# Combine stage of a graph layer: second layer norm's mean folded into a centred weight, output row's low part taken from PSUM by VectorE

### What is the reference?

```python
def _layernorm(x, axis=-1, eps=1e-05):
    m = jnp.mean(x, axis=axis, keepdims=True)
    v = jnp.var(x, axis=axis, keepdims=True)
    return (x - m) / jnp.sqrt(v + eps)
...
xn = _layernorm(x, axis=-1)
x = x + gnn(xn, edge_attr_64, edge_index, ...) + mix(xn[None], ...)[0]
x = x + (_layernorm(x, axis=-1) @ ffn_weight.T + ffn_bias)
```

### What does the change do?

The weight of the ffn loses the mean of each of its rows during setup, so that the product no longer depends on the mean of its input. In `combine`, ScalarE then only scales (`Copy` with `rs`); `nm` and `sh` are gone, and `ve` is computed by VectorE, after `nrm` is reduced. ScalarE's copy `oF` is gone, and the low part of the output row is computed by VectorE from PSUM as the last operation of its step; TensorE writes the next row to that PSUM tile only once this is done.

```diff
@@ setup, VectorE and TensorE
                 dve.wait_ge(weights_in, 16 * len(loads))
+                nc.vector.tensor_reduce(ffn_mean[:], ffn_nat[:], AX_X, ALU.add).then_inc(ffn_centred, 1)
+                dve.wait_ge(ffn_centred, 1)
+                nc.vector.tensor_scalar(ffn_less[:], ffn_mean[:], -1.0 / D, None, ALU.mult).then_inc(ffn_centred, 1)
+                dve.wait_ge(ffn_centred, 2)
+                for o in range(DC):
+                    nc.vector.tensor_scalar(ffn_mid[:, o, :], ffn_nat[:, o, :], ffn_less[:, o:o + 1], None,
+                                            ALU.add).then_inc(ffn_centred, 1)
...
+                pe.wait_ge(ffn_centred, 2 + DC)
...
-                                                 ffn_nat[:, o, i * P:(i + 1) * P], K.ident[:])
+                                                 ffn_mid[:, o, i * P:(i + 1) * P], K.ident[:])
@@ combine, GpSimd
                     if d.valid():
-                        d.wait(pool, S["mv"], HT)
-                        nc.gpsimd.tensor_scalar(ve[d.s][:], mv[d.s][:, :, 1], EPS, None, ALU.add).then_inc(S["ve"], 1)
-                        nc.gpsimd.tensor_scalar(nm[d.s][:], mv[d.s][:, :, 0], -1.0, None, ALU.mult).then_inc(S["nm"], 1)
                         d.wait(pool, S["ve"])
                         d.wait_free(pool, S["xm"], HT)
                         nc.gpsimd.tensor_tensor(rs[d.s][:], ve[d.s][:], K.neg_half[:, 0:HT], ALU.pow
                                                 ).then_inc(S["rs"], 1)
-
-                        d.wait(pool, S["nm"])
-                        d.wait(pool, S["rs"])
-                        nc.gpsimd.tensor_tensor(sh[d.s][:], nm[d.s][:], rs[d.s][:], ALU.mult).then_inc(S["sh"], 1)
...
-                        b.wait(pool, S["Oh"])
-                        nc.gpsimd.tensor_tensor(oT[b.s].low[:], oF[b.s][:], oT[b.s].high[:], ALU.subtract
-                                                ).then_inc(S["Ol"], 1)
@@ combine, VectorE
                         nc.vector.tensor_reduce(nrm[a.s][:], pk[a.s][:].rearrange("p t (h d) -> p t h d", h=MH),
                                                 AX_X, ALU.add).then_inc(S["nrm"], 1)
+                    if d.valid():
+                        d.wait(dve, S["mv"], HT)
+                        d.wait_free(dve, S["rs"])
+                        nc.vector.tensor_scalar(ve[d.s][:], mv[d.s][:, :, 1], EPS, None, ALU.add).then_inc(S["ve"], 1)
+                    if a.valid():
...
+                    if b.valid():
+                        b.wait(dve, S["Oh"])
+                        b.wait_free(dve, S["F"])
+                        nc.vector.tensor_tensor(oT[b.s].low[:], psO[:], oT[b.s].high[:], ALU.subtract
+                                                ).then_inc(S["Ol"], 1)
@@ combine, TensorE
                         if not_first(b):
-                            pe.wait_ge(S["Oh"], b.j)
+                            pe.wait_ge(S["Ol"], b.j)
@@ combine, ScalarE
-                        nc.scalar.copy(oF[b.s][:], psO[:]).then_inc(S["Oc"], 1)
                         nc.scalar.copy(oT[b.s].high[:], psO[:]).then_inc(S["Oh"], 1)
...
                         d.wait(act, S["rs"])
-                        d.wait(act, S["sh"])
...
-                            nc.scalar.activation(xm[d.s][:, n, :], x1[d.slot(4)][:, n, :], ACT.Identity,
-                                                 scale=rs[d.s][:, n:n + 1], bias=sh[d.s][:, n:n + 1]
-                                                 ).then_inc(S["xm"], 1)
+                            nc.scalar.activation(xm[d.s][:, n, :], x1[d.slot(4)][:, n, :], ACT.Copy,
+                                                 scale=rs[d.s][:, n:n + 1]).then_inc(S["xm"], 1)
```

More of the change, by code:

```diff
@@ L240, in setup @@
         ffn_nat = t.sb("ffn_nat", [P, DC, D])
+        ffn_mean = t.sb("ffn_mean", [P, DC])
+        ffn_less = t.sb("ffn_less", [P, DC])
+        ffn_mid = t.sb("ffn_mid", [P, DC, D])
         weT = t.sb("weT", [R, C])
@@ L276, in setup @@
         vec, dst_ready, rows_ready, parts = t.sems("setup_vec", "dst_ready", "rows_ready", "bias_parts")
-        sel_set, split, fills_set, edge_set, fills_out, n2m_copied = t.sems(
-            "sel_set", "weights_split", "fills_set", "edge_set", "fills_out", "n2m_copied")
+        sel_set, split, fills_set, edge_set, fills_out, n2m_copied, ffn_centred = t.sems(
+            "sel_set", "weights_split", "fills_set", "edge_set", "fills_out", "n2m_copied", "ffn_centred")
         loads = [
@@ L1281, in combine @@
         dif, o = two("dif", [P, HT, C]), two("o", [P, HT, C])
-        oT, oF = two_split("oT", [P, HT * P]), two("oF", [P, HT * P])
+        oT = two_split("oT", [P, HT * P])
         x1 = [t.sb(f"cb_x1{s}", [P, HT, D]) for s in range(4)]
-        bn, mv, ve, sh = two("bn", [P, HT, 6]), two("mv", [P, HT, 2]), two("ve", [P, HT]), two("sh", [P, HT])
-        nm = two("nm", [P, HT])
+        bn, mv, ve = two("bn", [P, HT, 6]), two("mv", [P, HT, 2]), two("ve", [P, HT])
         rs, xm, y = two("rs", [P, HT]), two("xm", [P, HT, D]), two("y", [P, HT, D])
@@ L1296, in combine @@
         edge_in, y_out = t.slots("cb_edge_in", 4), t.slots("cb_y_out")
-        names = ("mr xn T Th Tl q ex phi pk nrm nre rn qn N Nc Nh Nl gs ge gb beta dif db o O Oc Oh Ol F x1 bn mv ve nm rs sh "
+        names = ("mr xn T Th Tl q ex phi pk nrm nre rn qn N Nc Nh Nl gs ge gb beta dif db o O Oh Ol F x1 bn mv ve rs "
                  "xm M Mh Ml Y y").split()
@@ L1407, in body @@
                     a = st.back(2)
+                    b = st.back(3)
                     d = st.back(5)
@@ L1438, in body @@
                         d.wait_free(dve, S["ve"])
-                        d.wait_free(dve, S["nm"])
                         dve.wait_ge(S["bn"], (d.j + 1) * HT).then_inc(K.dve_waits, 1)
```

### What did one profiled run look like?

The page is one execution under the profiler, slowest core; times in us unless marked ns, Lnnn a source line. Parts: engine busy times, 40 slices in busy tenths (PEclk is TensorE's granted clock), DMA queues, the critical chain, the costliest instruction groups (busy, mean ns, idle before and its releaser), DMA issues. The chain is left out here.

```text
span 3715.6 us, 84077 instructions
## 1 busy us (share of the span) xinstructions
PE 3248.4 (87%) x20933; PEld 2755.7 (74%) x20933; DVE 2893.8 (78%) x7476; ACT 1996.9 (54%) x4420; POOL 2664.4 (72%) x3464
## 2 busy tenths in 40 slices
PE   3877889888989999898099979999999999999998
PEld 2544556677878888787055568998999889999998
DVE  4666677777778777786867768888888888888887
ACT  2444455533333333332034467777777777777776
POOL 4655567677777777776033368888888888888886
PEclk8999999989999999999555589999999999999999
DMA  4999999965555555554079933333333333333332
GB/s 128 211 207 199 210 242 255 245 194 165 168 167 169 166 167 166 167 166 126 14 170 186 190 107 101 100 100 99 102 102 102 101 101 101 100 99 101 102 102 69
DMA packets 440153, 535.66 MB, mean 144 GB/s; under 512 B 119685, under 2 KB 326813, under 8 KB 427361
## 3 DMA queue, kind: packets, MB, share of 16 engines
q1 hardware_dynamic: 383652, 432.00, 43.7%
q0 software_dynamic: 56448, 103.06, 11.1%
HBM read 326.83 MB, written 208.03 MB: 144 GB/s over the span
## 5 line engine op out<-in xcount | busy, mean ns | idle before, releaser
L1344 POOL DMA_INDIRECT cb_ax<-run_tab,cb_last_edge x392 | 432.1, 1102 | 110.0 <-issue 90.1
L738 POOL DMA_INDIRECT at_kv<-kvqs_tab,at_idx x392 | 391.0, 997 | 120.1 <-issue 119.1
L744 POOL DMA_INDIRECT at_qd<-kvqs_tab,at_idx x392 | 373.3, 952 | 119.4 <-issue 118.5
L920 ACT ACTIVATE at_ex<-at_z,minus_one 128x512 f32<-128x512 f32 x196 | 141.7, 723 | 568.9 <-DVE at_z L779 568.9
L1605 ACT ACTIVATE cb_xm<-cb_x,cb_sh,cb_rs 128x256 f32<-128x256 f32 x392 | 214.7, 595 | 323.4 <-POOL cb_rs L1362 281.6
L551 DVE TENSOR_TENSOR pj_pr<-pj_psP,b_kvqs 128x512 f32<-128x512 f32 x392 | 243.3, 683 | 176.0 <-DMA kvqs_tab<-pj_pr 174.8
L889 PE MATMUL at_acc<-at_xn,at_phi 128*128 128x257 f32 x1568 | 374.9, 382 | 0.0
L225 POOL DMA_INDIRECT pos_tab<-pj_pos x294 | 299.6, 1019 | 83.3 <-issue 75.7
L179 PE MATMUL at_psK<-mixk_high,at_xnT_low 128*128 128x256 f32 x784 | 248.5, 317 | 84.3 <-DVE at_z L779 84.1
L628 ACT ACTIVATE pj_xn<-pj_x,pj_mr 128x256 f32<-128x256 f32 x392 | 214.2, 595 | 194.5 <-DVE pj_mr L557 193.8
L889 PEld LDWEIGHTS at_acc<-at_xn,at_phi 128*128 128x128 f32 x1568 | 286.4, 192 | 33.9 <-issue 0.4
(11 more groups left out here) (264 smaller groups left out, 11906.4 us busy)
## 6 DMA issues: line engine op xcount, KB each, us to landing
kvqs_tab<-pj_pr SPq DMA_DIRECT2D x98, 1024.0 KB
pj_x<-in_x_dram SPq DMA_DIRECT2D x98, 512.0 KB, 10.4
at_x<-in_x_dram SPq DMA_DIRECT2D x98, 512.0 KB, 4.3
cb_x<-in_x_dram SPq DMA_DIRECT2D x196, 256.0 KB, 2.8
out_dram<-cb_y SPq DMA_DIRECT2D x196, 256.0 KB, 2.0
vj_tab<-at_vj SPq DMA_DIRECT2D x98, 256.0 KB, 2.6
ag_vj<-vj_tab SPq DMA_DIRECT2D x98, 256.0 KB, 5.7
run_tab<-ag_rows SPq DMA_DIRECT2D x98, 256.0 KB, 5.8
```

What stands on the lines that cost most here:

```text
L738: nc.gpsimd.indirect_dma_start(out=kv[st.slot(6)][:, n, :], out_offset=None, in_=K.kvqs_tab.rearrange("n (a c) -> (n a) c", a=2), in_offse ...
L744: nc.gpsimd.indirect_dma_start(out=qd[st.slot(6)][:, n, :], out_offset=None, in_=K.kvqs_tab.rearrange("n (a c) -> (n a) c", a=4), in_offse ...
L1344: nc.gpsimd.indirect_dma_start(out=ax[st.slot(8)][:, n, 0, :], out_offset=None, in_=K.run_tab[:, :], in_offset=bass.IndirectOffsetOnAxis(a ...
```

### How fast was the old version?

| | before |
|---|---|
| median of 3 runs | 3721.34 us (3698.66 to 3721.58) |
| the profiled execution | 3717.35 us, span 3715.6 us |
| busy over the span | PE 87%, PEld 74%, DVE 78%, ACT 54%, POOL 72% |
| chain that ended last, largest shares | POOL 22%, issue 15% |

### What did the forecast say?

GpSimd was taken to bound combine's 7.8 us step; with 1.6 us removed, TensorE and VectorE would bind at 7.4 us, gaining 0.3 to 0.4 us a step, 60 to 80 us over 196 steps: likeliest 3655 us, range 3605 to 3705.

### Did it help?

Change in run time: -3.1%.

The changed kernel takes 3598.55 us (median of 4 runs, 3594.07 to 3605.26) against 3721.46 us before (4 runs, 3698.66 to 3733.02): a ratio of 0.9692, 95% interval [0.9656, 0.9727] (the two medians alone make 0.967). The profiled executions have spans of 3592.3 and 3715.6 us, 123.3 us apart.

A forecast was written before the change was run, and what follows sets the result against it.

The forecast's parts named there:

- GpSimd sets the step, and the chain of waits runs over it: Combine stage: GpSimd's 6.9 us busy a step plus issue time bound the 7.8 us step; TensorE and VectorE wait for it.
- 1.6 us leave GpSimd, but only the distance to the next engine is gained: Combine: four operations and a 0.2 us wait leave GpSimd, 1.6 us a step; the gain ends where TensorE and VectorE bind.
- TensorE and VectorE then stand at 7.4 us: Combine after the change: the bound passes to these two engines, leaving a gain of 0.3 to 0.4 us a step.
- The first of these terms: TensorE in combine: without its 0.4 us wait for the output row it stands at 7.4 us a step.
- The second: VectorE in combine: low part (0.35 to 0.4 us) and epsilon (0.15 us) raise 6.75 to 7.3 us, with gaps about 7.4.
- The way to a slower kernel: Combine: VectorE's waits stay, power starts 0.8 us later, step 8.3 us, kernel about 3820 us; slower by over 1%: 0.05.
- the ring from variance over power and high part to the next variance: Rival in combine: latency of this chain around the engines, not GpSimd's fullness, set the step; no chance given.

### Why the kernel became faster, and by almost twice what was forecast

The change made the kernel 3.1% faster (ratio 0.9692, interval 0.9656 to 0.9727) because GpSimd's program had filled the combine stage's step, and the change took about a fifth of GpSimd's busy time away (6.89 us a step before, 5.41 us after). The step fell from 7.75 to 7.16 us, 0.588 us over 195 intervals or 115 of the 123 us. The number that shows the cause: with work of the same shapes put back on GpSimd alone, its results read by nobody and the other engines' work as in the changed kernel, the step was 7.69 us again and the kernel 0.9961 of the time before.

Point by point:

- *GpSimd sets the step, and the chain of waits runs over it.* Right, by that run. The waits for it (TensorE's 0.4 us a step for the output row) and behind it (VectorE's 0.8 us for a high part that ScalarE wrote late) vanished with the change.
- *1.6 us leave GpSimd, but only the distance to the next engine is gained.* Right in kind: GpSimd's busy time fell by 1.47 us a step and its 0.2 us wait ahead of the shift went too. With the output row's low part alone moved to VectorE the step was 7.30 us, with the centred weight alone 7.17 us. Gains of 0.45 and 0.58 us would make 1.03 us; together they gave 0.59 us, since TensorE, full from then on, stops the fall at 7.16 us.
- *TensorE and VectorE then stand at 7.4 us, so 0.3 to 0.4 us a step, 60 to 80 us, are gained.* This is the step that failed: both terms were too long (TensorE's floor measured 7.16 us, VectorE's 6.94 us), and the gain was 0.59 us a step. The forecast of 3655 us was 56 us too high. The measured 3598.55 us are just below its range of 3605 to 3705 us; by the ratio, 0.9692 x 3721.46 = 3607 us, the time is just inside it.
- *The first of these terms.* TensorE's 7.4 us were its matmuls' busy share (95%) of the old step. That busy time holds the modelled ends of pipelined matmuls: 281 ns are given for a product that is followed by the next one 0.12 us later, so at each wait a piece of idle time counts as busy. Three products in a row in the kernel before (start, us, operation):

```profile
3214.31 0.28 PE L181 MATMUL cb_psF<-G_high,cb_qnT_high 128*128 128x256 f32 x1
...
3214.43 0.28 PE L179 MATMUL cb_psF<-G_high,cb_qnT_low 128*128 128x256 f32 x1
...
3214.55 0.28 PE L180 MATMUL cb_psF<-G_low,cb_qnT_high 128*128 128x256 f32 x1
```

They start 0.12 us apart and are given 0.28 us each. The weight loads gave a closer figure: 360.57 us busy in 400, which is 0.901 x 7.752 = 6.99 us a step before and 392.54 / 400 x 7.164 = 7.03 us after, when TensorE ran without a gap at 7.16 us. Perfetto Trace Analysis in the Trainium skill, section Identifying the Most-Contended Engine, says that matmul busy share is a poor measure of the room left, and names the weight loads' share among what should be read in its place; the trace agrees, with 95% matmul busy beside a step that could still fall by 7.6%.
- *The second.* VectorE's 7.4 us were its busy time plus the rows' durations for the new work plus gaps. With TensorE's two bias products left out of the changed kernel, VectorE was busy all the time and the step was 6.94 us: that is what its work takes. The epsilon was put at 0.15 us and lasts 157 ns, the low part at 0.35 to 0.4 us and lasts 410 ns, so the durations were right. Its operations overlap at their ends when nothing is waited for: the new subtraction lasts 0.42 us but puts the next operation only 0.33 us later, the epsilon 0.16 and 0.06 us. And where an operation was followed by a wait, its last 0.09 us counted as busy in full. By starts, the 345.99 us of 400 before are 6.71 us a step; with 0.33 and 0.06 us for the new work, and 0.09 us less at each of the two places where VectorE waited for the high part and for TensorE's `psY`, the estimate is 6.92 us.

VectorE in the changed kernel, with GpSimd's power (start, us, operation):

```profile
3214.56 0.24 DVE L1442 BATCH_NORM_AGGREGATE cb_mv<-cb_bn 128x2 f32<-128x6 f32 x2
...
3215.29 0.16 DVE L1450 TENSOR_SCALAR cb_ve<-cb_mv 128x2 f32<-128x2 f32 x1
3215.35 0.16 DVE L1453 TENSOR_SCALAR cb_ge<-cb_ge 128x2 f32<-128x2 f32 x1
...
3215.79 0.74 POOL L1369 TENSOR_TENSOR cb_rs<-cb_ve,neg_half 128x2 f32<-128x2 f32 x1 [0.91 <-ACT cb_qnT_high L1603]
...
3217.55 0.42 DVE L1482 TENSOR_TENSOR cb_oT_low<-cb_psO,cb_oT_high 128x256 fp32r<-128x256 f32 x1
3217.88 0.68 DVE L1416 TENSOR_TENSOR cb_x<-cb_x,cb_psF 128x512 f32<-128x512 f32 x1
...
3219.21 0.69 DVE L1423 SCALAR_TENSOR_TENSOR cb_psQ<-cb_ex,cb_psQ 128x512 f32<-128x512 f32 x1
3219.81 0.68 DVE L1428 TENSOR_TENSOR cb_xnT_low<-cb_psT,cb_xnT_high 128x512 fp32r<-128x512 f32 x1
```

Starts, not durations, give the price: 3217.55 to 3217.88 for the low part, 3215.29 to 3215.35 for the epsilon, 3219.21 to 3219.81 for an operation of 0.69 us. The same two operations, `psQ` and then `xnT_low`, in the kernel before, with the wait between them, and ahead of them the variance and the power:

```profile
3213.32 0.24 DVE L1442 BATCH_NORM_AGGREGATE cb_mv<-cb_bn 128x2 f32<-128x6 f32 x2
...
3215.57 0.73 POOL L1362 TENSOR_TENSOR cb_rs<-cb_ve,neg_half 128x2 f32<-128x2 f32 x1
...
3217.57 0.69 DVE L1422 SCALAR_TENSOR_TENSOR cb_psQ<-cb_ex,cb_psQ 128x512 f32<-128x512 f32 x1
3219.02 0.69 DVE L1427 TENSOR_TENSOR cb_xnT_low<-cb_psT,cb_xnT_high 128x512 fp32r<-128x512 f32 x1 [0.76 <-ACT cb_xnT_high L1575]
```

There `psQ` counts 0.69 us and then 0.76 us idle; without the wait it would have cost 0.60 us.

- *The way to a slower kernel: VectorE keeps its waits, and the power starts later.* It did not come about. VectorE's wait for the high part is 0.0 after. Nor does the power start later: in the rows above it starts 0.99 us after the variance is complete (3214.80 to 3215.79), where it was 2.01 us before (3213.56 to 3215.57), since the late GpSimd came to it only then. Over 400 us of the stage the means are 1.0 and 2.3 us. GpSimd now has time to spare and waits for the epsilon (49 us in 800). ScalarE's wait for the power, 1.5 us a step before, is 0.2 us in 800.

Whether the ring from variance over power and high part to the next variance is a limit of its own, just above TensorE's, stays open: with only the low part moved the step stopped at 7.30 us, 0.14 us short of the floor, with a chain that runs mainly over GpSimd, and in part over ScalarE, TensorE and VectorE. No run took that ring apart.

### What carries over to other kernels?

When an engine is to be relieved, the gain is the distance to the next floor, so the floor deserves the care: add up starts to starts of back-to-back work (or the weight loads on TensorE), not busy shares, which count the ends of operations that a wait cut off. Two reliefs of one bottleneck are not to be added: the first may already reach the next engine. And work with results that nobody reads, put on the suspected engine alone, shows what that engine's time costs (such work also delays what stands behind it in the engine's order).

### What did the runs show of the hardware?

ScalarE's scaled row cost 100 ns less without the per-partition bias. With `Identity`, scale and bias (the run with only the low part moved):

```profile
L1607 ACT ACTIVATE cb_xm<-cb_x,cb_sh,cb_rs 128x256 f32<-128x256 f32 x216 | 118.3, 595 | 170.3 <-POOL cb_rs L1362 147.8 <-POOL cb_sh L1367 22.5
```

and with `Copy` and scale alone (the run with only the centred weight):

```profile
L1612 ACT ACTIVATE cb_xm<-cb_x,cb_rs 128x256 f32<-128x256 f32 x222 | 99.4, 495 | 0.5 <-POOL cb_rs L1369 0.4
```

595 against 495 ns for the same 128x256 tile. ScalarE: Activation LUTs in the Trainium skill, section What ACT_TABLE_LOAD costs, gives about 93 ns for each per-partition operand; the two rows agree, though function and operand changed together here.
